# Constants and semaphores of an opening block, and which queue issues the first loads

## The diff under test

GpSimd makes the constants in the opening block instead of the main one. ScalarE issues there only the first quarter of the rows (x, t = 0). SP issues W_in (now in the order 0, 1, 2) and W_out there as before; the other row loads, the six parameter loads, the router and a_param are issued by SP at the head of the main block. The opening block raises only the Mamba phase's loop semaphores, split 4, 26, 25 and the rest over SP, ScalarE, VectorE and TensorE; SP raises those of the experts in the main block, behind its loads. TensorE waits for the router's weights behind the first projections instead of ahead of them.

```diff
--- before.py
+++ after.py
@@ -116,16 +116,23 @@
         return self.loop_sems[-1]
 
 
-def start_loop_sems(nc, loop_sems, first_loads):
+SHARES = (4, 26, 25)
+
+
+def start_loop_sems(nc, loop_sems, first_loads, fill):
 
     with nc.Block() as block:
         for n, on in enumerate((block.sync, block.scalar, block.vector, block.tensor)):
             def _(e, n=n):
                 if n < 2:
                     first_loads[n](e)
-                for s in loop_sems[n::4]:
+                for s in loop_sems[sum(SHARES[:n]):sum(SHARES[:n + 1]) if n < len(SHARES) else None]:
                     e.sem_inc(s, START)
             on(_)
+
+        @block.gpsimd
+        def _(g):
+            fill(g)
 
 
 def make_constants(m, zeros, zeros_made, cum):
@@ -1443,26 +1450,32 @@
             "(r p) d -> p r d", p=P)).then_inc(x_loaded[t], 16)
 
     def sync_loads(sp):
-        for g, (r0, r1) in ((1, (4, 8)), (2, (8, 10)), (0, (0, 4))):
+        for g, (r0, r1) in ((0, (0, 4)), (1, (4, 8)), (2, (8, 10))):
             sp.dma_start(win_raw[:, r0:r1, :],
                          a["W_in"][r0 * P:r1 * P, :].rearrange("(r p) d -> p r d", p=P)).then_inc(win_loaded[g], 16)
         sp.dma_start(win_raw[0:NH, 10, :], a["W_in"][DT0:DPROJ, :]).then_inc(win_loaded[2], 16)
         sp.dma_start(wout_raw, a["W_out"].rearrange("(r p) i -> p r i", p=P)).then_inc(wout_loaded, 16)
+
+    def scalar_loads(act):
+        load_x(act, 0)
+
+    def later_loads(sp):
+        load_x(sp, 1)
+        for dst, src in ((dt_bias, "dt_bias"), (neg_a, "A_log")):
+            sp.dma_start(dst[:, :], a[src].partition_broadcast(P)).then_inc(par_loaded, 16)
+        sp.dma_start(conv_w[:, :, :], a["conv_w"].rearrange("(r p) w -> p r w", p=P)).then_inc(par_loaded, 16)
+        for dst, src in ((conv_b, "conv_b"), (norm_w, "norm_w")):
+            sp.dma_start(dst[:, :], a[src].rearrange("(r p) -> p r", p=P), allow_slow_non_contiguous=True).then_inc(par_loaded, 16)
+        load_x(sp, 2)
+        sp.dma_start(d_skip[:, :], a["Dp"].partition_broadcast(P)).then_inc(par_loaded, 16)
+        load_x(sp, 3)
         load_router(sp)
         sp.dma_start(r["a_param"][:, :], a["a_param"].rearrange("(k p) -> p k", p=P), allow_slow_non_contiguous=True).then_inc(
             soft_loaded, 16)
 
-    def scalar_loads(act):
-        load_x(act, 0)
-        act.dma_start(conv_w[:, :, :], a["conv_w"].rearrange("(r p) w -> p r w", p=P)).then_inc(par_loaded, 16)
-        for dst, src in ((conv_b, "conv_b"), (norm_w, "norm_w")):
-            act.dma_start(dst[:, :], a[src].rearrange("(r p) -> p r", p=P), allow_slow_non_contiguous=True).then_inc(par_loaded, 16)
-        for dst, src in ((dt_bias, "dt_bias"), (neg_a, "A_log"), (d_skip, "Dp")):
-            act.dma_start(dst[:, :], a[src].partition_broadcast(P)).then_inc(par_loaded, 16)
-        for t in range(1, 4):
-            load_x(act, t)
-
     def on_sync(sp):
+        later_loads(sp)
+        r["start_experts"](sp)
         for k in range(3):
             sp.wait_ge(win_loaded[k], 16 * (1 + (k == 2)))
         sp.wait_ge(wout_loaded, 16)
@@ -1491,8 +1504,8 @@
     def on_tensor(pe):
         pe.wait_ge(c["ready"], 3)
         pe_setup(pe)
+        pe_before(pe)
         pe.wait_ge(w["loaded"][0], 16)
-        pe_before(pe)
         for s in range(NS):
             pe_slot(pe, s, 0)
             pe_slot(pe, s, 1)
@@ -1517,7 +1530,6 @@
         dve_end(v)
 
     def on_gpsimd(g_):
-        c["fill"](g_)
         pool_before(g_)
         for s in range(NS):
             pool_slot(g_, s, 0)
@@ -2429,6 +2441,12 @@
         bufs = moe_buffers(m, r["shared"])
         first = moe_stage(c, w, slots_in, x1[:, :], r, moe_sems["f1_"], bufs, (5, 2, 4, 3, 7))
         second = moe_stage(c, w, slots_in, out[0, :, :], r, moe_sems["f2_"], bufs, (1, 2, 4, 6, 7))
+        def start_experts(sp):
+            for sems in moe_sems.values():
+                for s in sems.loop_sems:
+                    sp.sem_inc(s, START)
+
+        r["start_experts"] = start_experts
         arena = m.sb("arena", [P, ARENA])
         r["group_sems"] = {tag: (m.sem(tag + "counts_ps"), m.sem(tag + "group_step")) for tag in ("ra_", "rg_")}
         with ExitStack() as until_griffin:
@@ -2461,7 +2479,7 @@
                               then=lambda sp: load_x1(sp, 0, 2))
         experts_2 = moe_phase(r, second, griffin["tables_made"])
         phases = mamba, experts_1, griffin, experts_2
-        start_loop_sems(nc, [*in_mamba.loop_sems, *(s for sems in moe_sems.values() for s in sems.loop_sems)], mamba["first_loads"])
+        start_loop_sems(nc, in_mamba.loop_sems, mamba["first_loads"], c["fill"])
         with nc.Block() as block:
             for engine, on in (("sync", block.sync), ("tensor", block.tensor), ("scalar", block.scalar), ("vector", block.vector),
                                ("gpsimd", block.gpsimd)):
```

## The computation

```python
x = u                                                   # (1, 2048, 256)
x = x + mamba2(layernorm(x), W_in, conv_w, conv_b, dt_bias, A_log, Dp, norm_w, W_out)
x = x + experts(layernorm(x), router_w, gate_w, up_w, down_w)
x = x + griffin(layernorm(x), ...)
x = x + experts(layernorm(x), router_w, gate_w, up_w, down_w)

def mamba2(u, ...):
    z, xBC, dt = split(u @ W_in.T)
    xBC = silu(causal_conv4(xBC, conv_w) + conv_b);  x, B, C = split(xBC)
    dt = softplus(dt + dt_bias);  A = -exp(A_log)
    y = chunked_scan(x, B, C, dt, A) + Dp * x
    yg = y * silu(z);  yg = yg * rsqrt(mean(yg * yg) + 1e-5)
    return (yg * norm_w) @ W_out.T
```

## The kernel as it stood

| | before |
|---|---|
| time, median of 3 runs | 840.92 us |
| profiled execution, its own time | 841.44 us |
| profiled execution, span | 839.4 us |
| TensorE busy | 727.0 us (87%) |
| VectorE / ScalarE / GpSimd busy | 457.4 / 363.6 / 365.9 us |
| 0 to 13.58 us: TensorE, VectorE, ScalarE busy | 0.00 / 0.00 / 0.00 us |
| 13.58 to 17.60 us: TensorE, VectorE, GpSimd busy | 0.00 / 0.00 / 3.93 us |
| 17.60 to 25.20 us: TensorE, VectorE busy | 6.36 / 6.31 us |

### Profiler output for the unedited kernel

The page is one execution under the profiler, slowest core; times in us unless marked ns, Lnnn a source line. Parts: engine busy times, 40 slices in busy tenths (PEclk is TensorE's granted clock), DMA queues, the critical chain, the costliest instruction groups (busy, mean ns, idle before and its releaser), DMA issues. The chain is left out here.

```text
span 839.4 us, 12644 instructions
## 1 busy us (share of the span) xinstructions
PE 727.0 (87%) x3204; PEld 536.3 (64%) x3205; DVE 457.4 (54%) x1259; ACT 363.6 (43%) x764; POOL 365.9 (44%) x538
## 2 busy tenths in 40 slices
PE   1769888989898899889956799999999999999993
PEld 1547666767675565455634577878888776566662
DVE  1834659676876764243324555575566555544432
ACT  1383757786776431113103456356546533111110
POOL 2123346676666755245444232442342133545452
PEclk9776989999999999999988899999999999999998
DMA  7476068776411113722213000000000010222221
GB/s 220 171 188 216 15 209 234 175 209 202 121 57 64 33 58 97 205 58 69 63 57 101 0 1 0 14 13 6 6 14 13 1 33 31 77 64 67 65 69 44
DMA packets 51647, 70.14 MB, mean 84 GB/s; under 512 B 11208, under 2 KB 39504, under 8 KB 51600
## 3 DMA queue, kind: packets, MB, share of 16 engines
q1 hardware_dynamic: 39184, 45.98, 19.0%
q0 software_dynamic: 7776, 21.49, 8.8%
q10 hardware_dynamic: 4640, 2.13, 1.0%
HBM read 42.71 MB, written 26.87 MB: 83 GB/s over the span
## 5 line engine op out<-in xcount | busy, mean ns | idle before, releaser
L1915 PE MATMUL b<-arena 128*128 128x256 f32 x384 | 86.7, 381 | 6.0 <-ACT arena L2043 6.0
L1609 PE MATMUL b<-down,shared 128*128 x336 | 83.1, 392 | 5.6 <-issue 2.7
L1620 ACT ACTIVATE shared<-b 128x512 f32<-128x512 f32 x42 | 25.1, 597 | 138.0 <-PE b L1582 138.0
L1582 PE MATMUL b<-gate,shared 128*128 x168 | 80.7, 603 | 2.8 <-ACT shared L1615 2.2
L1915 PEld LDWEIGHTS b<-arena 128*128 128x128 f32 x384 | 71.5, 190 | 17.4 <-ACT arena L2043 5.7
L1669 POOL DMA_INDIRECT shared<-slots_in,row_now_again x42 | 40.3, 961 | 92.2 <-DVE shared L1657 91.0
L1582 PE MATMUL b<-up,shared 128*128 x168 | 79.0, 593 | 0.0
L1609 PEld LDWEIGHTS b<-down,shared 128*128 128x128 f32 x336 | 62.2, 195 | 16.4 <-issue 9.3
L1081 DVE SCALAR_TENSOR_TENSOR b<-arena,b 128x256 f32<-128x256 f32 x144 | 59.8, 481 | 9.7 <-ACT b L878 9.5
L1663 POOL DMA_INDIRECT shared<-slots_in,row_now x46 | 45.6, 992 | 36.6 <-DVE row_now L1629 16.3
L1642 DVE TENSOR_TENSOR shared<-shared,b 128x512 f32<-128x512 f32 x42 | 28.8, 687 | 56.1 <-PE b L1582 50.0
(11 more groups left out here) (305 smaller groups left out, 1574.1 us busy)
## 6 DMA issues: line engine op xcount, KB each, us to landing
slots_in<-zeros SPq DMA_DIRECT2D x16, 1040.0 KB, 9.6
down<-csd SPq DMA_DIRECT2D x16, 512.0 KB, 4.7
gate<-in_L_ffn_gate_w_dram SPq DMA_DIRECT2D x1, 4096.0 KB, 14.5
up<-in_L_ffn_up_w_dram SPq DMA_DIRECT2D x1, 4096.0 KB, 16.8
down<-in_L_ffn_down_w_dram SPq DMA_DIRECT2D x1, 3072.0 KB, 15.3
x<-in_L_attn_a_u_dram ACTq DMA_DIRECT2D x4, 512.0 KB, 6.4
x<-x SPq DMA_DIRECT2D x8, 256.0 KB, 5.5
arena<-in_L_attn_b_up_W_dram SPq DMA_DIRECT2D x2, 768.0 KB
```

The source lines that it names most:

```text
L1582: last = pe.matmul(bank[:, :], xT[:, k, :], w[name][:, bass.ds(ex, 1), k, :].rearrange("p a f -> p (a f)"), start=(k == 0), stop=(k == KD ...
L1609: last = pe.matmul(b_y[:, 0:D], hT[:, k, :], w["down"][:, bass.ds(ex, 1), k, :].rearrange("p a f -> p (a f)"), start=(k == 0), stop=(k == ...
L1620: act.activation(sg[:, :], b_gate[:, :], ACT.Silu).then_inc(sg_done, 1)
L1915: last = pe.matmul(up_banks[f % 3][:, half * ST:(half + 1) * ST], w[name][:, k, f * P:(f + 1) * P], x1nT[:, k, :], start=(k == 0), stop=(k ...
```

## Measured

Faster: a run takes 0.53% less time than it did.

| | before | changed |
|---|---|---|
| median of 12 runs | 841.86 us (840.48 to 844.81) | 837.97 us (834.60 to 841.61) |
| ratio to before | | 0.9947, 95% interval 0.9930 to 0.9964 |
| profiled execution, its own time | 841.44 us | 835.01 us |
| profiled execution, span | 839.4 us | 833.1 us |

The change gains 841.86 x (1 - 0.9947) = 4.5 us by the ratio of the runs, between 3.0 and 5.9; the two medians alone are 3.9 us apart. The profiled execution of the changed kernel lies at the fast edge of its runs, that of before near the median of its own, so the 6.3 us between the two spans flatter the change. What the two traces say of the head is told next.

A forecast was written before the change was run, and what follows sets the result against it. It took the head to be bound by the opening block, then by the parameter loads that ScalarE's exponential awaits. About 5 us from the earlier exponential and nearly 1 from statistics gave 840.9 - 6 = 835 us, range 829.5 to 838.8.

The forecast's parts named there:

- Faster by over 0.5%: Whole kernel: outcome given chance 0.72, against 0.25 for within 0.5% and 0.03 for slower by over 0.5%.
- a later wait would take over: Head: not all 12.5 us of the shorter opening block are kept, as ScalarE's exponential wants all six parameter loads.
- When it would end: Wait for the parameters at ScalarE's exponential: last load, Dp, issued near 13, landing 4.8 later near 17.5, allowing 15 to 20.
- Nearly an us from statistics: Head: nearly an us more gained from statistics that VectorE now gets through while it waits.
- From the exponential on, the work is the same: Scaled W_out copies, first rows and dt chain stay the same work, beginning about 22.25 - 17 = 5 us earlier.
- the 5 + 1 of the forecast: Head: about 5 us from the earlier exponential plus nearly an us from VectorE's statistics, 6 in the sum.
- The later start of the gate load is no cost: SP's queue: the 4 MB gate load starts later but ends before the csd store wants the queue.
- The strongest way to the other side: SP's one queue drains one behind the other, parameters land at 24 or later instead of before 22; kernel takes 843 us.

## Afterwards

### Why the prediction was nearly right, and what it missed

Forecast were 835.0 us, 5.9 less than before, with a range of 829.5 to 838.8; measured 837.97 us, near the upper end, and 4.5 us less by the ratio (3.0 to 5.9). "Faster by over 0.5%", held likeliest, came out by a hair: 0.53% in this set of runs and 0.45% in a second one.

The main cause of the gain: before, nothing computed until the opening block closed at 13.58 us and GpSimd had made the constants behind it, so the first transposes started at 17.62. Now they start at 6.22, and ScalarE's exponential, which needs all six parameter loads and on which the first rows wait, runs at 15.77 instead of 22.25 us. With only the constants moved it ran at 17.90, and the kernel took 0.9963 of before (0.9945 to 0.9982). At the first output projection two profiles of each kernel show 6.0 to 6.4 us of gain; the timed runs show 4.5, and 3.8 in a second set.

- That a later wait would take over, and that it is the one for the parameters: right. With the parameters issued ahead of two row loads the exponential ran 3.0 us earlier still (12.79), the first output projection 3.5 earlier, and the kernel took 0.9928 of before (0.9900 to 0.9957).
- When it would end: the prediction had Dp, the last parameter, issued near 13 us and landing near 17.5, within 15 to 20; it was issued at 11.89 and landed at 15.8 (16.2 in a second profile). The working does not give 13: from 5.3, with the 6.8 us that ScalarE took from the start of the first parameter's issue to Dp's and 2 for two row loads, it comes to 14.1, and to 18.9 for the landing. Both terms were too large. On SP the five issues ahead of Dp took 5.7 us and the two row loads 1.0, and the landing took 3.9 us, not 4.8. So the exponential came 6.5 us earlier (5.8 in the second pair of profiles), not 5.
- "Nearly an us from statistics": the size was about right, the reason wrong. From the exponential to the first rows' transposes it took 3.00 us before (22.25 to 25.25) and 1.76 after (15.77 to 17.53), because ScalarE's scaled copies of W_out no longer waited 1.13 us for TensorE to transpose it: the transposes were done at 11.87. VectorE's statistics were not what these waited for.
- "From the exponential on, the work is the same": this is the step that failed. The work is the same, its speed is not. TensorE, done with the weights, idled 5.66 us in wait of the parameters; its granted clock fell from 1.00 to 0.50, the 1.2 GHz level, and the first rows' transposes and the dt multiplications behind them took 1.94 and 3.58 us instead of 1.07 and 1.95. The transposes started 7.7 us earlier than before, the projection behind them only 5.3. With six multiplications put into that wait the clock stayed at 1.00, the groups took 1.09 and 2.42 us, and the projection started at 21.66 instead of 23.59. The Trainium skill says in "TensorE: Matmul & The Clock Gate", Part 1, that a block gates TensorE's clock by how busy it has recently been; this trace agrees.
- The clock also gave something back. The second rows' transposes took 1.12 us in both profiles of the kernel before and 0.66 in both of the changed one, and from them to the csd store (SP's first store of the running sums of dt) it took 6.8 and 5.3 us before, 5.7 and 4.0 after.
- So the 5 + 1 of the forecast is met by other terms: 6.5 at the exponential, 1.2 at the copies, 2.4 lost and 1.1 won back by the clock make 6.4 us at the csd store (5.8, 1.5, 2.5 and 1.3 make 6.1 in the second pair). That the sum was so near is luck in part.
- "The later start of the gate load is no cost": it is none, but in the first pair of profiles there was no later start either, 17.39 against 17.60 us (in the second 17.98 against 17.23). It landed at 31.8, ahead of the csd store at 38.1.
- The two parts do not add up. With the constants moved alone the kernel took 839.16 us, 0.9963 of before (0.9945 to 0.9982); with all but the constants changed 839.19 us, 0.9964 (0.9938 to 0.9989). What the new shares of the semaphores, the order of W_in and the later wait for the router brought beside the moved loads was not taken apart. The first kept the clock and started the projection at 24.04 us, the second lost the clock and started it at 23.48, and the whole change started it at 23.59 and 24.04. At the first output projection the first was 6.0 us ahead of before, the second 4.9, and both together 6.0 to 6.4: each part alone brings most of what both bring.
- The 6 us are what the traces show up to the first output projection. That the timed runs show about 4 is not explained. With nothing altered, the changed kernel's runs spread over 7 us (834.60 to 841.61), and two profiles of it differ by 3.4 us between the first output projection and the first expert. From the first Griffin projection to the end it took 391.4 and 390.8 us, against 390.5 and 390.3 before, a loss of 0.9 and 0.5. Whether the changed kernel loses 2 us on average, or the profiles happened to favour it, two profiles of each can't tell.

The strongest way to the other side, one queue draining so slowly that the parameters land at 24 us, didn't come about: all six landed by 15.8 (16.2), with W_in, W_out and two row loads on the same queue.

### What to carry to other kernels

Before you shorten a start, list the waits that stand behind the one you remove, with the time at which each would end by itself: the gain runs only to the next of them, and two changes that each shorten the front wait need not add: here each alone brought about 3 us and both about 4. Put small loads that everything waits for ahead of large ones on their queue; here that alone moved the head of the changed kernel by 3.0 us more. And where an earlier start leaves TensorE idle in the middle of its work, count the clock that it loses there against the gain, here 2.4 us at the first projection; filling the wait with idle work won 1.9 of it back there, which the kernel's time did not show clear of its noise.

### What the runs showed of the hardware

The granted clock in the records does not fit the durations of the first work. It reads 1.00 from 0 to 17.6 us of the kernel before and through the first transposes, yet 18 weight loads took 3.71 us there, 206 ns each, as slow as in the stretch at 0.50 (8 in 1.57 us, 196 ns each, in the changed kernel at 17.5); at 25.2 the kernel before took 0.86 us for 8, 108 ns each. The weight loads (PEld) in the timelines of before and changed:

```profile
17.62 3.71 PEld L608 LDWEIGHTS b<-ident,arena 128*128 128x128 f32 x18 [17.29 <-POOL tri_gt L170]
...
25.22 0.86 PEld L631 LDWEIGHTS b<-ident,arena 128*128 128x128 f32 x8 [1.47 <-issue]
```

```profile
6.19 1.57 PEld L615 LDWEIGHTS b<-ident,arena 128*128 128x128 f32 x8 [5.85 <-issue]
...
10.78 0.86 PEld L623 LDWEIGHTS b<-ident,arena 128*128 128x128 f32 x8
...
17.50 1.57 PEld L638 LDWEIGHTS b<-ident,arena 128*128 128x128 f32 x8 [5.86 <-issue]
```

"TensorE: Matmul & The Clock Gate", Part 1, in the Trainium skill has the throttled state as the default, which activity releases; the durations agree with that and the recorded clock doesn't. Every kernel here starts slow in this way, but it doesn't weigh the same. Before, these transposes stand ahead of the exponential at 22.25; in the changed kernel they are done at 11.87, ahead of the last parameter. What this added to the gain was not measured apart.

The clock also reads differently in two executions of one kernel. In one profile of the kernel before it was 0.50 from 30 to 33 us, in the other 1.00; the first rows' projection took 5.39 and 3.70 us, and still the second rows' transposes started at 37.73 and 37.71. Behind them it rose again at about 40.5 us in the second profile and stayed at 0.50 in the first, the next eight projection multiplications took 2.81 and 3.62 us, and the csd store came at 43.0 and 44.5.

SP's issue of norm_w, which like conv_b ahead of it is read in pieces of 4 bytes, took 2.96 us where most issues take 0.4 to 0.6. It took 2.31 us with the row load x1 moved behind it. That a full queue holds the issuing engine there would fit, but wasn't tested.
